# Four-step one-hots on VectorE, 32-bit register tables, and three opening chunks in the last layer of a GNN kernel

## The edit

- `lohot` gets a last axis of four steps. Every fourth step VectorE makes it for four steps by one `tensor_tensor` of 125x4 elements; the ring holds four such blocks. GpSimd makes none. TensorE reads its weights from it with a stride of four elements, and waits on VectorE's semaphore for it at every fourth step.
- The low columns of the steps are f16 (`steplo`), those of the keys stay f32 (`stepkey`).
- `gate_at` and `ends_at` are 32-bit and no longer 16-bit; all three tables of register values start on rows of 16 bytes, for which allocations are reordered. The loaded gates and ends pass through a register `max` with 1 before the wait.
- `W1p` shares the memory of `lohot`.
- In layer 4, chunk 2 is summed with chunks 0 and 1: all groups but the last ahead of the last group of any, in banks 4 and 5. The last chunk's transposes and products come one group later.

```diff
-    lohot = sb("lohot", [128, RING, 128], F16)
+    lohot = sb("lohot", [128, LORING, 128, LOS], F16)          # LORING = LOS = 4
...
-    gate_at = DG[0:1, 0:NGATE].bitcast(U16)[:, 0:NGATE]
-    ends_at = DG[0:1, NGATE:NGATE + NW // 2].bitcast(U16)[:, 0:NW // 2]
+    ends0 = -(-NGATE // 4) * 4
+    gate_at = DG[0:1, 0:NGATE].bitcast(I32)
+    ends_at = DG[0:1, ends0:ends0 + NW // 2].bitcast(I32)
...
+                    sp.reg_alu(gate, sp.to_reg(free[j]), 1, ALU.max)
-                    sp.wait_ge(s_free, free[j])
+                    sp.wait_ge(s_free, gate)
...
-            for s in range(1, NSTEP, 2):
-                if s % PS == 1:
-                    pool.wait_ge(s_tlo, s // PS + 1)
-                if s >= RING:
-                    pool.wait_ge(s_cnt, s - RING + 1)
-                pool.tensor_scalar(lohot[:, s % RING, 0:TR], iota_lo[:, 0:TR], steptab[:, 1, s:s + 1], None,
-                                   ALU.is_equal).then_inc(s_plo, 1)
...
-                act.wait_ge(s_cnt, ends[j % LOADS])
+                act.reg_alu(count, act.to_reg(ends[j % LOADS]), 1, ALU.max)
+                act.wait_ge(s_cnt, count)
...
-                if s % 2 == 0:
-                    dve.tensor_scalar(lohot[:, s % RING, 0:TR], iota_lo[:, 0:TR], steptab[:, 1, s:s + 1], None,
-                                      ALU.is_equal)
+                if s % LOS == 0:
+                    dve.tensor_tensor(lohot[:, s // LOS % LORING, 0:TR, :], iota_lo,
+                                      steplo[:, s:s + LOS].unsqueeze(1).broadcast_to([128, TR, LOS]),
+                                      ALU.is_equal).then_inc(s_los, 1)
...
-                pe.matmul(Pf[:, bass.ds(bank[s % LOADS], KEYS)], lohot[:, s % RING, :], keyhot[:, s % RING, :],
+                pe.matmul(Pf[:, bass.ds(bank[s % LOADS], KEYS)], lohot[:, s // LOS % LORING, :, s % LOS], keyhot[:, s % RING, :],
                           start=False, stop=True, skip_group_check=True).then_inc(s_cnt, 1)
...
-                    aggregate(0, 0, 3, lambda q: tile_work(NC - 1, 4, q, 1), range(NC - 1))
+                    aggregate(0, 0, 3, lambda q: tile_work(NC - 1, 4, q, 2), range(NC - 1))
                     pe.wait_ge(s_aev, PAIRS)
                     aggregate(1, 1, 3, lambda q: None, range(NC - 1))
+                    for tiles in pairs(CT):
+                        aggregate(2, 2, 3, lambda q: None, range(NC - 1), tiles)
                     aggregate(0, 0, 3, lambda q: None, [NC - 1])
                     aggregate(1, 1, 3, lambda q: None, [NC - 1])
-                elif k > 1:
-
-                    for h, tiles in enumerate(pairs(CT)):
-                        pe.wait_ge(s_aev, PAIRS + (h + 1 if k == 2 else pairs_before(i - 1)))
+                    for tiles in pairs(CT):
+                        aggregate(2, 2, 3, lambda q: None, [NC - 1], tiles)
+                elif k > 2:
+
+                    for tiles in pairs(CT):
+                        pe.wait_ge(s_aev, PAIRS + pairs_before(i - 1))
                         aggregate(i, k, 3, lambda q: None, tiles=tiles)
```

More of the change, by code:

```diff
@@ L26 @@
 I32 = mybir.dt.int32
-U16 = mybir.dt.uint16
 ACT = mybir.ActivationFunctionType
@@ L53 @@
 RING = 8
+LOS = 4
+LORING = 4
 GATE = 4
@@ L136, in gnn @@
     Xf = SX[:, XS0:].bitcast(F32).rearrange("p (t d) -> p t d", d=D)
+    bank_at = sb("bank_at", [1, NS], I32)
+    DG = sb("DG", [128, CT * TR], F32)
     W = sb("W", [128, HB, 2 * D], F32)
     W3 = sb("W3", [128, HB, D], F32)
-    W1p = sb("W1p", [128, HB, 2, D], F16)
     sums = sb("sums", [3 * NT, N], F16)
-    DG = sb("DG", [128, CT * TR], F32)
     B12 = sb("B12", [128, 2, D], F32)
@@ L152, in gnn @@
     mhalf = tabs[0:TR, 5, :]
-    bank_at = sb("bank_at", [1, NS], I32)
-    lohot = sb("lohot", [128, RING, 128], F16)
+    lohot = sb("lohot", [128, LORING, 128, LOS], F16)
+    W1p = lohot.rearrange("p r c s -> p (r c s)")[:, 0:HB * 2 * D].rearrange("p (h a d) -> p h a d", h=HB, a=2)
     stats = sb("stats", [128, CT, 6], F32)
@@ L178, in gnn @@
     o += KEYS
[L179 to L182, removed]
+    iota_lo = S.bitcast(F16)[:, o:o + TR * LOS].rearrange("p (c s) -> p c s", s=LOS)
+    o += TR * LOS
+    steplo = SX[:, o:o + NS]
+    o += NS
+    stepkey = SX[:, o:o + 2 * NS].bitcast(F32)
+    o += 2 * NS
     assert o <= XS0, o
     NGATE = NS // GATE
-    gate_at = DG[0:1, 0:NGATE].bitcast(U16)[:, 0:NGATE]
-    ends_at = DG[0:1, NGATE:NGATE + NW // 2].bitcast(U16)[:, 0:NW // 2]
+    ends0 = -(-NGATE // 4) * 4
+    gate_at = DG[0:1, 0:NGATE].bitcast(I32)
+    ends_at = DG[0:1, ends0:ends0 + NW // 2].bitcast(I32)
     o = 0
@@ L232, in gnn @@
     s_hots = sem("step_one_hots_ready")
-    s_plo = sem("pool_lo_one_hots_ready")
+    s_los = sem("step_lo_one_hots_ready")
     s_go = sem("steps_may_go")
@@ L382, in _ @@
             sp.wait_ge(s_tab, PIECES + 1)
+            gate = sp.alloc_register("gate")
             for j0 in range(0, NGATE, LOADS):
@@ L506, in _ @@
                            allow_small_or_imprecise_dtypes=True))
-            link(pool.iota(iota_lo, pattern=[[1, 126]], base=0, channel_multiplier=0,
+            link(pool.iota(iota_lo, pattern=[[1, TR], [0, LOS]], base=0, channel_multiplier=0,
                            allow_small_or_imprecise_dtypes=True))
-            link(pool.memset(lohot[:, :, TR:128], 0.0))
+            link(pool.memset(lohot[:, :, TR:128, :], 0.0))
             for c, (p0, p1) in enumerate(((0, 32), (32, 64), (64, 128))):
-                link(pool.memset(lohot[p0:p1, :, TR + c:TR + c + 1], 1.0))
+                link(pool.memset(lohot[p0:p1, :, TR + c:TR + c + 1, :], 1.0))
             pool.sem_inc(s_pc, 1)
-            for s in range(1, NSTEP, 2):
-                if s % PS == 1:
-                    pool.wait_ge(s_tlo, s // PS + 1)
-                if s >= RING:
-                    pool.wait_ge(s_cnt, s - RING + 1)
-                pool.tensor_scalar(lohot[:, s % RING, 0:TR], iota_lo[:, 0:TR], steptab[:, 1, s:s + 1], None,
-                                   ALU.is_equal).then_inc(s_plo, 1)
             for n, (a, b) in enumerate(POWERS):
@@ L567, in _ @@
                 act.wait_ge(s_places, p + 1)
-                act.activation(steptab[:, 1, p * PS:(p + 1) * PS], P[:, KB[p], PS:2 * PS], ACT.Copy
+                act.activation(steplo[:, p * PS:(p + 1) * PS], P[:, KB[p], PS:2 * PS], ACT.Copy
                                ).then_inc(s_tlo, 1)
@@ L574, in _ @@
             act.wait_ge(s_tab, PIECES + 1)
+            count = act.alloc_register("count")
             for j in range(PAIRS_W):
@@ L740, in hots @@
                     dve.wait_ge(s_cnt, s - RING + 1)
-                if s % 2 == 0:
-                    dve.tensor_scalar(lohot[:, s % RING, 0:TR], iota_lo[:, 0:TR], steptab[:, 1, s:s + 1], None,
-                                      ALU.is_equal)
-                dve.tensor_scalar(keyhot[:, s % RING, :], iota_key, steptab[:, 0, s:s + 1], None,
+                if s % LOS == 0:
+                    dve.tensor_tensor(lohot[:, s // LOS % LORING, 0:TR, :], iota_lo,
+                                      steplo[:, s:s + LOS].unsqueeze(1).broadcast_to([128, TR, LOS]),
+                                      ALU.is_equal).then_inc(s_los, 1)
+                dve.tensor_scalar(keyhot[:, s % RING, :], iota_key, stepkey[:, s:s + 1], None,
                                   ALU.is_equal).then_inc(s_hots, 1)
@@ L754, in _ @@
                 dve.wait_ge(s_tlo, p + 1)
-                link(dve.scalar_tensor_tensor(steptab[:, 0, piece(p)], P[:, KB[p], 0:PS], 1.0, tmpk[:, piece(p)],
+                link(dve.scalar_tensor_tensor(stepkey[:, piece(p)], P[:, KB[p], 0:PS], 1.0, tmpk[:, piece(p)],
                                               ALU.add, ALU.mult))
@@ L997, in ready @@
                 def ready(h):
-                    if k < 2:
-                        dve.wait_ge(s_used, 3 * NC * NC + 2 * NC - 1 + k)
+                    if k < 3:
+                        dve.wait_ge(s_used, 3 * NC * NC + 4 * (NC - 1) + 1 + k + h * (k == 2))
                     else:
@@ L1004, in layer4 @@
                 dve.wait_ge(s_xr[k % 2], len(ROWS) * (16 * (4 - k % 2) + 8 * (i + 2 - k % 2)))
-                normalise(i, k, PAIRS + pairs_before(i), 2 * ((3 * NC + k) % 2), rneigh, ready, k >= 2)
+                normalise(i, k, PAIRS + pairs_before(i), 4 if k == 2 else 2 * ((3 * NC + k) % 2), rneigh, ready, k >= 2)
             chunks(dve, layer4)
@@ L1050, in _ @@
                 pe.wait_ge(s_hots, s + 1)
-                if s % 2:
-                    pe.wait_ge(s_plo, s // 2 + 1)
-                pe.matmul(Pf[:, bass.ds(bank[s % LOADS], KEYS)], lohot[:, s % RING, :], keyhot[:, s % RING, :],
+                if s % LOS == 0:
+                    pe.wait_ge(s_los, s // LOS + 1)
+                pe.matmul(Pf[:, bass.ds(bank[s % LOADS], KEYS)], lohot[:, s // LOS % LORING, :, s % LOS], keyhot[:, s % RING, :],
                           start=False, stop=True, skip_group_check=True).then_inc(s_cnt, 1)
```

(7 more changed lines are left out.)

## The computation

```
def gcn(x, W, b):                                  # used three times
    xw = x @ W
    dinv = rsqrt(segment_sum(1, dst) + 1)
    msg = xw[src] * (dinv[src] * dinv[dst])[:, None]
    return segment_sum(msg, dst) + (dinv * dinv)[:, None] * xw + b

h = relu(gcn(x, W1, b1)); h = relu(gcn(h, W2, b2))
x = layernorm(x + gcn(h, W3, b3))
sparse = keep_top_32_of_each_row(x @ W_neigh)
x = layernorm(x + x @ W_self + segment_sum(sparse[src], dst) / max(degree, 1)[:, None])
```

## Baseline

| | before |
|---|---|
| time, median of 3 (lowest to highest) | 930.18 us (929.5 to 934.53) |
| time of the profiled execution | 929.7 us |
| span of the profiled execution | 927.9 us |
| mean granted TensorE clock | 0.958 |
| PE busy | 819.3 us (88%) |
| DVE busy | 487.2 us (53%) |
| ACT busy | 216.0 us (23%) |
| POOL busy | 275.5 us (30%) |

### Profiler output for the unedited kernel

One profiled execution on the slowest core, in us unless ns is written; L12 is line 12 of the kernel. 1 busy time (PEld: TensorE's weight loads), 2 busy tenths in 40 slices (PEclk: granted clock), 3 DMA queues, 4 the chain that ended last, 5 costly groups with the idle time before them and its releaser, 6 DMA issues.

```text
span 927.9 us, 16212 instructions
## 1 busy us (share of the span) xinstructions
PE 819.3 (88%) x5180; PEld 542.0 (58%) x5180; DVE 487.2 (53%) x1650; ACT 216.0 (23%) x315; POOL 275.5 (30%) x377
## 2 busy tenths in 40 slices
PE   3577777657669999999999999999999998999997
PEld 1222222222225654555565555798899987999996
DVE  7699999879774222212221122236778666622222
ACT  0025567789781010111000000001111111000000
POOL 2599999879750000000000000021321121110000
PEclk9989888889679999999999999999999999999999
DMA  7100000000000100014010002311222143131110
GB/s 181 26 1 1 1 1 1 10 1 6 4 26 1 28 1 23 22 50 111 1 28 1 23 23 72 89 28 45 63 65 57 36 110 101 41 83 50 51 45 22
DMA packets 38034, 35.49 MB, mean 38 GB/s; under 512 B 3856, under 2 KB 37900, under 8 KB 37975
## 3 DMA queue, kind: packets, MB, share of 16 engines
q1 hardware_dynamic: 37615, 34.25, 14.1%
q10 hardware_dynamic: 360, 0.47, 0.4%
HBM read 19.77 MB, written 14.46 MB: 37 GB/s over the span
## 4 chain that ended last, share of the span: by engine, by line
PE 61%; DVE 18%; ACT 10%; issue 5%; SPq 2%; ACTq 2%; POOL 1%; DVEq 1%; DMA 0%; POOLq 0%
PE P L1077 29%; PE P L1087 21%; DVE SX L744 9%; ACT AT L583 4%; ACT P L588 4%; PE P L1149 4%; DVE lohot L742 3%; PE P L1053 3%; PE P L1199 2%; PE P L1132 2%; SPq L385 1%; DVE SX L987 1%; DVE B L981 1%; ACTq L578 1%; POOL SX L556 1%
## 5 line engine op out<-in xcount | busy, mean ns | idle before, releaser
L1087 PE MATMUL P<-SX,AT 125*125 125x256 f16 x2500 | 280.3, 274 | 0.0
L1087 PEld LDWEIGHTS P<-SX,AT 125*125 (+1 forms) x2500 | 275.7, 137 | 1.5 <-DVE SX L916 0.2
L1077 PE MATMUL P<-AT,SX 125*128 (+2 forms) x1400 | 272.4, 354 | 0.0
L1053 PE MATMUL P<-SX,lohot 128*128 128x500 f16 x548 | 168.4, 438 | 71.6 <-DVE SX L744 41.1
L520 POOL TENSOR_SCALAR lohot<-SX 128x125 f16<-128x125 f16 x274 | 211.6, 788 | 45.9 <-PE P L1053 33.4
L1077 PEld LDWEIGHTS P<-AT,SX 125*128 125x128 f16 x1400 | 128.4, 98 | 136.9 <-issue 3.2
L744 DVE TENSOR_SCALAR SX<-SX 128x500 f16<-128x500 f16 x548 | 184.6, 377 | 0.0
L1053 PEld LDWEIGHTS P<-SX,lohot 128*128 128x128 f16 x548 | 59.6, 109 | 180.1 <-issue 158.5
L540 POOL TENSOR_TENSOR SX<-SX,B 125x1024 f32<-125x1024 f32 (+1 forms) x7 | 14.8, 2117 | 354.5 <-DMA SX<-in_x 354.5
L583 ACT ACTIVATE AT<-P 128x1000 f16<-128x1000 f32 x79 | 78.2, 994 | 90.1 <-PE P L1053 90.0
L848 DVE SCALAR_TENSOR_TENSOR SX<-P,tabs,SX 125x256 f16<-125x256 f32 (+1 forms) x50 | 20.9, 478 | 129.4 <-ACT SX L620 129.4
(11 more groups left out here) (117 smaller groups left out, 390.2 us busy)
## 6 DMA issues: line engine op xcount, KB each, us to landing
SX<-xparts SPq DMA_DIRECT2D x15, 448.0 KB
SX<-in_x SPq DMA_DIRECT2D x12, 448.0 KB
xparts<-SX SPq DMA_DIRECT2D x10, 448.0 KB
base<-SX SPq DMA_DIRECT2D x25, 112.0 KB
SX<-base SPq DMA_DIRECT2D x6, 448.0 KB
out<-SX SPq DMA_DIRECT2D x12, 224.0 KB
xparts<-SX SPq DMA_DIRECT2D x23, 112.0 KB
SX<-xparts SPq DMA_DIRECT2D x15, 52.0 KB
```

Source lines behind the costliest of these rows:

```text
L1053: pe.matmul(Pf[:, bass.ds(bank[s % LOADS], KEYS)], lohot[:, s % RING, :], keyhot[:, s % RING, :], start=False, stop=True, skip_group_check ...
L1077: last = pe.matmul(P[:, 2 * (k % 2) + h, 0:nt * TR], lhs, rhs, start=first and u == 0 and a == 0, stop=final and u == n - 1 and a == 1)
L1087: last = pe.matmul(P[0:TR, 2 * (k % 2) + j // 2, (j % 2) * D:(j % 2 + 1) * D], lhs, rhs, start=first and u == 0 and a == 0 and j % 2 == 0, ...
```

## On the chip

The edit saved 3.4% of the run time.

| | before | after |
|---|---|---|
| time, median (lowest to highest) | 929.84 us (929.04 to 934.53) | 899.07 us (897.46 to 899.61) |
| time after over time before | | 0.9656 (95% interval 0.9622 to 0.9691) |
| span of the profiled execution | 927.9 us | 897.8 us |
| granted TensorE clock, mean | 0.958 | 0.977 |
| DVE busy, POOL busy | 487.2 us, 275.5 us | 459.0 us, 64.8 us |

The kernel is 30.8 us faster. By the marks of the two timelines 4.9 us were won ahead of the first step, 21.9 us between it and layer 1, and 3.4 us in the layers.

The account below looks back on a forecast made before the run. VectorE and GpSimd were taken to bound the count's first half, ScalarE as well later. From 930 us, 10 for one-hots, 11 for register loads and 4 for layer 4 were subtracted: 905 us, range 890 to 921.

Parts of the forecast that it names:

- The pace of a step: Count, first 350 steps: four steps cost 1.44 us on VectorE, 0.37 us a step with TensorE's stops, gaining about 10 us.
- The strongest rival: Count: four-step operation at one element a cycle, strided weight loads slow TensorE; 0.44 us a step, 938 us; slower 0.06.
- ScalarE's limit met earlier: Count after some 350 steps: ScalarE's 2 us a pair keeps the remaining 40 pairs as slow as before.
- The registers: SyncE's and ScalarE's loads: 32-bit tables take a third of the time; 4 us before the first step, 7 later.
- The register maximum: Ahead of the waits on loaded gates and ends: it hides under running operations.
- Layer 4: TensorE's 5.1 us wait for the last chunk's norm: later transposes and chunk 2's sums fill most, 4 us.
- GpSimd's idleness: GpSimd without its one-hots: its being idle is by itself worth nothing.

## Review

### Why the prediction was right, and where a term was mis-sized

The forecast was 905 us (890 to 921); the time is 899.07 us. Nearly the whole distance of 6 us is in the count.

**The main cause.** Of the 30.8 us gained, 14.9 are the one-hots (with the register part in place they take the kernel from 917.63 to 902.7 us), 11.9 the registers and 3.6 layer 4. VectorE set the pace of the first 340 steps or so, and its period for four steps fell from 1.58 to 1.37 us; against the kernel with the registers alone these steps went from 137 to 121 us, and the others did not get shorter. Two things made the period shorter. GpSimd's share of the one-hots had slowed VectorE's long comparisons: with GpSimd kept busy on useless comparisons beside the changed kernel, for the first 400 steps, the period rose to 1.55 us and the time by 9.9 us, to 909.01 us. And one operation for four steps took over that share for nothing: it holds VectorE 0.33 us, as long as the two short comparisons that VectorE had made before (0.32 us). Neither is worth much without the other: with GpSimd's share moved over one step at a time the kernel was slower than before, 936.43 against 930.71 us, and with GpSimd kept busy the four-step operation left the period at 1.55 us, near the 1.58 of before.

**The pace of a step: right mechanism, mis-sized.** The forecast took 0.26 us for a long comparison and 0.4 us for the four-step one, 1.44 us for four steps, and 0.37 us a step with TensorE's stops. The long ones are 0.26 us; the four-step one holds 0.33 us. Its price had been taken from 1.75 us for an operation of 3000 elements plus a start. That is near the length of its record (0.42 us), but the next operation's record starts 0.33 us after it, and only this spacing counts in the period. The measured step is 0.357 us against 0.401 in the kernel before. 350 steps x 0.044 us are 15 us, where the forecast had 350 x 0.03, 10 us; this is the term that was off, and it accounts for nearly all of the 6 us. By the Trainium skill, "VectorE: DVE Perf Modes", section "What auto-detection actually checks", `tensor_tensor` reaches a mode of two elements a cycle if all operands are 16-bit with step one. The trace agrees: 500 elements in 0.33 us (0.42 by the record) are less than the 0.52 us that one element a cycle would take, an estimate by that page's 0.96 GHz. The strongest rival (one element a cycle and slower strided weight loads, 938 us) therefore did not come about; the weight loads of the count have a mean of 117 ns after, 109 before.

**ScalarE's limit met earlier: right.** The forecast said after some 350 steps. In the chain of waits of the kernel after ScalarE first appears at 148.6 us; at 0.357 us a step that is step (148.6 - 26.4) / 0.357 = 342. From there ScalarE copies a pair of windows about every 2 us, as before, and the 206 steps that are left take 91 us, with the registers alone 90: the faster one-hots shortened nothing there. VectorE did not leave the chain, though; of its time behind 148.5 us VectorE still has 24%, so how much is ScalarE's limit alone stays open.

**The registers: right, 11 us forecast, 11.9 measured.** With the 32-bit tables alone the kernel took 917.63 us in place of 929.51. A load of 32 registers took 2.08 us and not 6.65, a third as forecast; 4.1 us came back before the first step. The forecast had the parts simply add up. They do not: the register part is worth 11.9 us to the old one-hots and 920.0 - 902.7 = 17.3 us to the new ones. With 16-bit tables and the faster one-hots TensorE waited 37.6 us behind SyncE, against 27.3 before, and the layers took 4.0 us longer, which took back part of the 13.3 us won in the count; in the opening of layer 1 the granted clock was 0.84 against 0.90 before, and TensorE waited 1.8 us. Why is not shown. The register maximum ahead of each wait was said to hide; it was not run by itself, and ScalarE's pace of 2 us a pair is unchanged, so this is open.

**Layer 4: 4 us forecast, 3.6 measured, partly by luck.** The forecast took 5.1 us as the wait for the last chunk's norm. That is the total of four waits; three of them (0.89, 0.15 and 0.68 us) lie in layer 3, and only this one of the kernel before stands at the start of layer 4:

```profile
774.07 0.76 PE L1187 MATMUL P<-ident,SX 125*128 125x125 f32 x4 [3.38 <-DVE SX L910]
```

Two things that the forecast did not name made up for it. With layer 4 put back the kernel took 902.7 us; TensorE again waited 3.39 us for the norm, waited 0.90 us more for the last chunk's rows, and ran the 32 matmuls behind the first wait at a mean granted clock of 0.71 and not 1.00, in 4.87 us and not 3.66. A new wait of 1.1 us in the changed kernel takes part of that away.

**GpSimd's idleness "by itself is worth nothing": wrong.** The forecast held that taking work off GpSimd gains nothing in itself. Its sum came out well all the same, because it took the undisturbed spacing of the long comparisons, 0.26 us, as given. But that spacing is there only because GpSimd is idle: this is worth 9.9 us of the 30.8. What stays open is why the layers are 4.0 us longer with the one-hots alone (GpSimd's power operations and a lower clock come together in the opening of layer 1, and no run parted them), and what the start of a table on a row of 16 bytes does: SyncE's table did not move when its loads fell to a third, so there it is the width, but for ScalarE's table start and width changed together.

### What to carry to other kernels

Before a second engine is given a share of a busy engine's work, compare the spacing of the busy engine's operations while the second one works and while it doesn't: here the helper spared the busy engine 0.32 us in every four steps and cost it 0.18 of them again. Many small operations that differ in one value per partition can be one two-input 16-bit operation with that value as a broadcast operand of a few values side by side; the consumer then reads with a stride. And register loads in a sequencer belong to the cost of a step: a table of 16-bit entries took three times as long to load as one of 32-bit entries, and here it cost 11.9 us beside the old one-hots and 17.3 us beside the faster ones.

### What the hardware showed that I had not expected

- A 16-bit register entry took 0.21 us to load and a 32-bit one 0.065 us, from a table at the same place in SBUF.
- GpSimd's work slowed VectorE's one-input 500-element comparisons by 0.18 us in four (1.04 to 1.22 us), and its two-input operation not at all (0.33 us in both).
- Weight loads with a stride of four f16 elements have a mean of 117 ns in the count, against 109 ns contiguous. The granted clock of the count differed too (0.91 to 0.97 with the stride, 0.82 to 0.92 without), so the stride's own share is not parted from it.
